# Half of the second group's expert rows gathered into their own space and added by VectorE

**Profiler page.** The page is one execution under the profiler, slowest core; times in us unless marked ns, Lnnn a source line. Parts: engine busy times, 40 slices in busy tenths (PEclk is TensorE's granted clock), DMA queues, the critical chain, the costliest instruction groups (busy, mean ns, idle before and its releaser), DMA issues.

```text
span 888.0 us, 19486 instructions
## 1 busy us (share of the span) xinstructions
PE 704.0 (79%) x4422; PEld 596.0 (67%) x4422; DVE 672.8 (76%) x1859; ACT 471.6 (53%) x1340; POOL 659.1 (74%) x516
## 2 busy tenths in 40 slices
PE   0425463005999999789999997999999999999996
PEld 0314342004888888678888886788888888888885
DVE  5789999002898887669888875788888888888884
ACT  2658786204899998879899898111112121111110
POOL 0277777777777776788888888888888888888860
PEclk9999999999999999989999999899999999999997
DMA  9722365824777877679898988333334433334330
GB/s 255 290 96 105 119 218 211 299 92 144 230 244 242 245 238 231 196 175 214 201 214 201 206 202 185 37 52 60 62 64 80 69 59 62 61 60 62 62 53 24
DMA packets 132227, 131.49 MB, mean 148 GB/s; under 512 B 16736, under 2 KB 121568, under 8 KB 132064
## 3 DMA queue, kind: packets, MB, share of 16 engines
q1 hardware_dynamic: 83040, 93.33, 35.2%
q0 software_dynamic: 49152, 37.78, 22.2%
HBM read 64.66 MB, written 66.39 MB: 148 GB/s over the span
## 4 chain that ended last, share of the span: by engine, by line
PE 42%; POOL 28%; issue 13%; DMA 7%; ACT 5%; SPq 3%; DVE 2%; ACTq 1%; DVEq 0%; POOLq 0%
POOL expert_rows L397 28%; PE bank L747 7%; PE ob L772 6%; PE bank L750 6%; DMA xin<-expert_rows 5%; PE kvb L720 3%; PE bank L736 3%; PE bank L730 2%; PE kvb L802 2%; PE ob L759 2%; PE kvb L674 2%; PE kvb L804 2%; PE bank L713 2%; PE bank L677 1%; PE ob L684 1%
## 5 line engine op out<-in xcount | busy, mean ns | idle before, releaser
L415 POOL DMA_INDIRECT xres<-expert_out,gidx x256 | 404.9, 1582 | 80.3 <-issue 77.5
L397 POOL DMA_INDIRECT expert_rows<-xr,sidx x256 | 254.0, 992 | 119.9 <-issue 81.4
L1064 DVE TENSOR_SCALAR glu<-kvb,wslot 128x256 f32<-128x256 f32 x192 | 92.7, 483 | 118.3 <-PE kvb L674 62.1
L667 PE MATMUL bank<-cst,xin 128*128 128x128 f32 x384 | 78.5, 288 | 68.2 <-DMA xin<-expert_rows 66.9
L522 ACT ACTIVATE yo<-ob,xin 128x128 f32<-128x128 f32 x384 | 125.1, 394 | 5.1 <-PE ob L684 2.8
L674 PE MATMUL kvb<-xT,wslot 128*128 128x256 f32 x384 | 118.2, 390 | 5.4 <-issue 4.8
L684 PEld LDWEIGHTS ob<-wslot,hid 128*128 128x128 f32 x768 | 111.9, 191 | 15.4 <-DVE hid L1077 4.5
L510 ACT ACTIVATE xT<-bank 128x256 f32<-128x256 f32 x192 | 80.0, 416 | 73.5 <-PE bank L667 65.9
L684 PE MATMUL ob<-wslot,hid 128*128 128x128 f32 x768 | 117.4, 276 | 0.5 <-DVE hid L1077 0.5
L677 PE MATMUL bank<-xT,wslot 128*128 128x256 f32 x384 | 115.6, 383 | 0.0
L504 ACT ACTIVATE wslot<-W 128x386 f32 x192 | 107.1, 559 | 1.0 <-ACT W L496 1.0
(11 more groups left out here) (151 smaller groups left out, 1291.7 us busy)
## 6 DMA issues: line engine op xcount, KB each, us to landing
xin<-expert_rows SPq DMA_DIRECT2D x192, 160.0 KB
expert_out<-yo SPq DMA_DIRECT2D x192, 128.0 KB
expert_rows<-zeros SPq DMA_DIRECT2D x66, 160.0 KB, 2.2
W<-weights SPq DMA_DIRECT2D x1, 6176.0 KB, 19.4
spill<-xc SPq DMA_DIRECT2D x16, 320.0 KB, 2.2
expert_rows<-xr,sidx POOLq DMA_INDIRECT x256
xres<-expert_out,gidx POOLq DMA_INDIRECT x256
xc<-spill SPq DMA_DIRECT2D x16, 256.0 KB, 3.1
```

Of the source, the lines that this page charges most:

```text
L397: pool.indirect_dma_start(out=xs[g][:, :], out_offset=bass.IndirectOffsetOnAxis(ap=sidx[:, n:n + 1], axis=0), in_=row(s * TPS + t, 0, ROW) ...
L415: pool.indirect_dma_start(out=xres[:, (s * TPS + t) * E:(s * TPS + t + 1) * E], out_offset=None, in_=yd[g][:, :], in_offset=bass.IndirectO ...
L667: m = pe.transpose(XTB[q % 2][:, i * P:(i + 1) * P], xin[q][:, i * ROW:i * ROW + E], ident)
L1064: TS(glu[u][:], GLB[u][:, 0:FT], wslot[q % BUFS][:, WROW - 2:WROW - 1], LIMIT, ALU.add, ALU.min).then_inc(glu_ready, 1)
```

**Timings so far.**

| what | value |
|---|---|
| time, median of three runs | 888.81 us |
| lowest to highest | 886.97 to 891.55 us |
| the profiled execution | 890.01 us |
| span of its profile | 888.0 us |
| mean granted TensorE clock, share of full speed | 0.987 |
| busy over the span: PE, DVE, ACT, POOL | 79%, 76%, 53%, 74% |
| busy from 840 to 860 us, of 20: PE, DVE, ACT, POOL | 20.00, 16.84, 3.81, 16.58 us |
| indirect gathers (L415) | 256, mean 1582 ns |
| starts of `finish` (L1188) in the last three sequences of the loop and after | 825.23, 845.25, 865.27 us |
| last `finish` starts | 884.56 us |

**Reference program.**

```python
x = L0_attn_x                                   # 16 x 512 x 128
xn = _layernorm(x, axis=-1)
x = x + linear_attention(xn, W_qkv, W_out) + ffn(xn, ...)

def ffn(x, ...):                                # returns x + experts
    t = _rmsnorm(x, norm_scale)
    vals, idx = jax.lax.top_k(t @ gate_w.T + gate_b, 4)
    w = jax.nn.softmax(vals, axis=-1)
    combine = zeros(T, 32).at[arange(T)[:, None], idx].add(w)
    h = _swiglu(einsum('th,efh->tef', t, w1) + b1)
    out = einsum('tef,ehf->th', h * combine[:, :, None], w2) + combine @ b2
    return x + out
```

**Modification.** For the second group of sequences, the gathers of choices 0 and 1 no longer add: they copy their rows into the space of `W`, which no tile reads any more. Choices 2 and 3 still add into `xres` by DMA. VectorE adds the two copies into `xres` with one 128x512 operation each, `add_part(s-1, .., 0)` after the first two products of `sequence(s)` and `add_part(s-1, .., 1)` right after `normalise(s-1)`; for the last sequence both stand ahead of its `normalise`. The first of them waits for all the gathers of the sequence, and `finish` waits for the second. To that end the VectorE loop over pairs of sequences becomes two loops, one without and one with the additions. GpSimd's waits between choices are as before.

```diff
--- before.py
+++ after.py
@@ -27,6 +27,7 @@
 TPS = L // P
 H, D = 16, 8
 NE, TOPK, FF = 32, 4, 128
+APART = 2
 GROUPS = 2
 GSEQ = SEQS // GROUPS
 FT = 256
@@ -187,7 +188,7 @@
         tab_step, cnt_done, tabT_done, pads_ready, tabs_ready, gidx_ready = sems(
             "tab_step cnt_done tabT_done pads_ready tabs_ready gidx_ready")
         pads_done = [sem(f"pads_done{g}") for g in range(GROUPS)]
-        (dummy_done,) = sems("dummy_done")
+        dummy_done, part_step = sems("dummy_done part_step")
         xs_loaded = [sem(f"xs_loaded{q}") for q in range(BODY)]
         ft_done, xT_ready, w_ready, g_done, l_done = sems("ft_done xT_ready w_ready g_done l_done")
         glu_ready, lin_ready, silu_ready = sems("glu_ready lin_ready silu_ready")
@@ -242,6 +243,10 @@
         def row(n, first, width):
 
             return xr[:, ds(n * ROW + first, width)]
+
+        def kept(s, k):
+
+            return W[:, ds((s - GSEQ) * (APART * L) + k * L, L)]
 
         def cols(buf, n, width):
             return buf[:, ds(n * width, width)]
@@ -408,15 +413,20 @@
                 for k in range(TOPK):
                     for u in range(2):
                         s = pair_of * 2 + u
+                        apart = g and k < APART
                         if pair_of or k:
                             pool.wait_ge(added[u], 16 * TPS * (pair_of * TOPK + k))
                         for t in range(TPS):
                             n = (s * TPS + t) * TOPK + k
-                            pool.indirect_dma_start(
-                                out=xres[:, (s * TPS + t) * E:(s * TPS + t + 1) * E], out_offset=None,
-                                in_=yd[g][:, :], in_offset=bass.IndirectOffsetOnAxis(ap=gidx[:, n:n + 1], axis=0),
-                                compute_op=ALU.add,
-                            ).then_inc(added[u], 16)
+                            where = bass.IndirectOffsetOnAxis(ap=gidx[:, n:n + 1], axis=0)
+                            if apart:
+                                pool.indirect_dma_start(
+                                    out=kept(s, k)[:, t * E:(t + 1) * E], out_offset=None, in_=yd[g][:, :],
+                                    in_offset=where).then_inc(added[u], 16)
+                            else:
+                                pool.indirect_dma_start(
+                                    out=xres[:, (s * TPS + t) * E:(s * TPS + t + 1) * E], out_offset=None,
+                                    in_=yd[g][:, :], in_offset=where, compute_op=ALU.add).then_inc(added[u], 16)
 
         kv4 = kvb[:, :, :].rearrange("p b (t c) -> p (b t) c", t=2)
         K_OUT, V_OUT = kv4[:, :, 0:E], kv4[:, :, E:2 * E]
@@ -1180,20 +1190,35 @@
                            dn[:, 1, t0:t1, :].unsqueeze(2).broadcast_to([P, t1 - t0, D, H]), ALU.mult)
                 i.then_inc(att_ready, 1)
 
-            def finish(s, u):
+            def finish(s, u, parts):
 
                 dve.wait_ge(o_done, ready(s))
-                dve.wait_ge(added[u], (s - u) * (16 * TPS * TOPK // 2) + 16 * TPS * TOPK)
+                if parts:
+                    dve.wait_ge(part_step, (s - GSEQ) * APART + APART)
+                else:
+                    dve.wait_ge(added[u], (s - u) * (16 * TPS * TOPK // 2) + 16 * TPS * TOPK)
                 dve.wait_ge(fin_stored[u], (s - u) * (16 // 2) + 16)
                 TT(fin[u][:], kvb[:, 1, :], cols(xres, s, L), ALU.add).then_inc(fin_step, 1)
 
-            def sequence(s, u, before, more):
+            def add_part(s, u, k):
+
+                if k:
+                    dve.wait_ge(part_step, (s - GSEQ) * APART + k)
+                else:
+                    dve.wait_ge(added[u], (s - u) * (16 * TPS * TOPK // 2) + 16 * TPS * TOPK)
+                TT(cols(xres, s, L), cols(xres, s, L), kept(s, k), ALU.add).then_inc(part_step, 1)
+
+            def sequence(s, u, before, more, parts=False):
                 outer(s, u, 0)
                 outer(s, u, 1)
+                if parts:
+                    add_part(s - 1, 1 - u, 0)
                 dve.wait_ge(kc_done, s + 1)
                 TT(pk, CB[:, :], qf[u][:], ALU.mult).then_inc(pk_ready, 1)
                 if before:
                     normalise(s - 1)
+                if parts:
+                    add_part(s - 1, 1 - u, 1)
                 dve.wait_ge(s_done, s + 1)
                 TT(sm[u][:, :, :], QB[:, 0:(TPS - 1) * OV].rearrange("p (t c) -> p t c", c=OV),
                    headmask.unsqueeze(1).broadcast_to([P, TPS - 1, OV]), ALU.mult).then_inc(sm_ready, 1)
@@ -1204,18 +1229,23 @@
                     if r < ROW_HALVES:
                         sum_row(s, r)
                     if before and r == 1:
-                        finish(s - 1, 1 - u)
+                        finish(s - 1, 1 - u, parts)
                     if r == HALVES - 3 and more:
                         featurize(s + 1, 1 - u)
 
             featurize(0, 0)
             sequence(0, 0, False, True)
-            with dve.Fori(0, SEQS // 2 - 1) as i:
+            with dve.Fori(0, GSEQ // 2) as i:
                 sequence(i * 2 + 1, 1, True, True)
                 sequence(i * 2 + 2, 0, True, True)
-            sequence(SEQS - 1, 1, True, False)
+            with dve.Fori(GSEQ // 2, SEQS // 2 - 1) as i:
+                sequence(i * 2 + 1, 1, True, True, True)
+                sequence(i * 2 + 2, 0, True, True, True)
+            sequence(SEQS - 1, 1, True, False, True)
+            for k in range(APART):
+                add_part(SEQS - 1, 1, k)
             normalise(SEQS - 1)
-            finish(SEQS - 1, 1)
+            finish(SEQS - 1, 1, True)
 
 
 def constants(np):
```

**Forecast.** The prediction took a TensorE-VectorE loop of 20.02 us per sequence to bound the attention. Sum: 888.8 + 4.2 (second addition) + 0.4 (extra loop's entry) = 893.4 us, range 889.3 to 896.5 us.

**Effect.** The edit hardly moved the run time (+0.49%).

| | before | after |
|---|---|---|
| time, median | 888.78 us (16 executions) | 892.74 us (16 executions) |
| ratio after / before | | 1.0049, 95% interval 1.0025 to 1.0072 |
| span of the profiled execution | 888.0 us | 893.6 us |
| mean granted clock | 0.987 | 0.987 |

The change makes the kernel slower by about 4 us: the medians differ by 3.96 us, and the ratio of 1.0049 is 4.4 us, between 2.2 and 6.4 us. The predicted time was 893.4 us. A slowdown of over 0.5% was given the largest chance, 52%, and one within 0.5% got 44%; the measured 0.49% lies just under that line, and its interval, 0.25% to 0.72%, on both sides of it.

The account below looks back on a forecast made before the run.

Parts of the forecast that it names:

- nothing waits for the gathers: GpSimd in the attention: a plain gather may cost less than 1592 ns, but no engine waits for it; gain 0.
- the first addition costs nothing: VectorE, ahead of the product with the column sums (L1194): the addition fits into 1.17 us of idle time; cost 0.
- the second addition costs 0.60 us in each of seven sequences: VectorE, just ahead of the mask (L1198) in the packed stretch: TensorE's products come 0.60 us later, sequences 9 to 15, 4.2 us.
- the idle time later in the sequence doesn't take the delay: VectorE's later waits in each sequence: the forecast let them absorb none of the 0.60 us, so the loop grows by it.
- the strongest way to no slowdown: Rival: VectorE's idle time, about 3 us of each 20, absorbs the delay; period stays, 889 us; within 0.5% got 44%.
- the period is a loop between TensorE and VectorE: Attention: the two engines, not GpSimd, set the 20.02 us period; TensorE waits 0.71 us in one sequence for VectorE's products.
- the entry of the second VectorE loop costs 0.4 us: VectorE, at the start of the extra loop: 0.4 us added, a guess that no profile row carries.
- the last sequence hides its own two additions: VectorE, last sequence: its two additions fall into the wait for the last column sums, with no term in the sum.

**Why the prediction was right.**

The main cause: one VectorE operation of 128x512 in each of the last seven sequences, the second addition, stands right behind the normalising in a stretch where VectorE has no idle time and TensorE later waits for it, and it lengthens each of these sequences from 20.02 to 20.62 us. With that operation alone left out, 20.02 us and 889.11 us came back (ratio to before 0.9988, 0.9969 to 1.0008).

**That nothing waits for the gathers: held.** The plain gathers took on average 1051 ns of GpSimd against 1573 ns for an adding one, and GpSimd's last gather started at 821.87 us where it had been 858.09 us. In the attention of the kernel before, no instruction of TensorE or VectorE was idle for a gather, so 36 us earlier bought nothing. A kernel with the additions and without any plain gather had the same 20.62 us as the full change and took 893.75 us. The Trainium skill, in "Perfetto Trace Analysis", section "DMA Instruction — SWDGE (GPSIMD)", says that the profiled end of such a DMA is that of making its descriptors, not of moving the data. By that, the saving seen is one of GpSimd's time; no run here separates the two, and neither is waited for.

**That the first addition costs nothing: held.** It stands before the product with the column sums, where VectorE was idle for 1.17 us and is now idle for 0.57 us. With it alone left in place, the period was that of before, 20.02 us.

**That the second addition costs 0.60 us in each of seven sequences, 4.2 us: held.** The traces give (863.94 - 740.24) / 6 = 20.62 us against (858.91 - 738.81) / 6 = 20.02 us for six sequences, and 26.25 against 25.65 us from the last product to the last `finish`: 4.20 us. The size is the time from one operation's start to the next one's, 0.60 us, not the 0.68 us that a row shows as its length. The Trainium skill, in "VectorE: DVE Perf Modes", section "The DRAIN you can't avoid", has the next operation wait until the pipeline is empty, and start earlier where it isn't held. The trace fits the second: an operation starts 0.08 us before the row of the one ahead ends. A sum by the rows' lengths would have been 7 x 0.68 = 4.8 us.

**That the idle time later in the sequence doesn't take the delay: held.** VectorE was idle for about 3 us in 20, and the strongest way to no slowdown was that these waits absorb it. They don't, because they are waits for TensorE, which had itself started later: its weight load at the first column-wise sum waits for VectorE's product and starts 8.88 us behind the product with the sums, where it was 8.28 us, and its matmuls are idle for 0.41 us in each sequence where they showed no idle time before. The waits for TensorE at L1162 (L1152 before) are 9.0 us over sequences 9 to 13 in both traces; the whole sequence moved. The only slack that did absorb anything lies before the product with the sums. With both additions put there the kernel took 891.09 us and the period was 20.23 us: VectorE's work as in the full change, 0.21 us of cost in a sequence instead of 0.60 us, and 1.33 us instead of 4.20 us from the product of sequence 8 to the last `finish`.

**That the period is a loop between TensorE and VectorE: held, but one row was misread.** The prediction has TensorE waiting for VectorE's products, 11.1 us over the rows before. Those are waits of the weight loads. The matmuls of the loop show no idle time before, and by them alone TensorE would seem to set the period by itself. The runs say otherwise: 0.60 us more on VectorE lengthened a sequence by 0.60 us, and with both additions ahead of the product an overrun of 0.19 us lengthened it by 0.21 us. So TensorE had no slack to take a delay of VectorE, whatever its busy time says.

**That the entry of the second VectorE loop costs 0.4 us: missed.** It was a guess. From the product of sequence 8 (720.23 us), in the first loop, to that of sequence 9 (740.24 us), in the second, it is 20.01 us, as before the change. The term is 0; without it the sum is 893.0 us, against 892.74 us measured.

**That the last sequence hides its own two additions: held.** They stand in a wait for TensorE, and from the last pass over the query rows to the normalising it is 877.08 - 874.92 = 2.16 us before and 882.71 - 880.55 = 2.16 us after.

The median moved by 3.96 us and the ratio's interval allows 2.2 to 6.4 us, so the times alone don't fix the size; the 4.20 us are the traces' figure. The profiled spans differ by more, 5.6 us, as 1.43 us lie ahead of the changed stretch, nearly all of it scatter between executions.

**What to carry to other kernels.**

Before moving work from one engine to another, look at what waits for the engine that is relieved: here GpSimd was busy for 74% of the span and no one waited for it, so making it quicker gave nothing. On the engine that takes the work, find the stretch between its last wait and the point where its partner waits for it. Work added there was paid in full here, 0.60 us in every turn of the loop, although the engine was idle for about 3 us elsewhere in that turn. Work put just ahead of a wait was free up to the length of that wait, and two operations of which the second waits for the first needed more room than twice one. A row of busy time doesn't show that an engine has slack or sets the pace alone: look at what its weight loads wait for too.

**What the runs showed of the hardware.**

- An indirect gather that copies kept GpSimd busy for 1051 ns on average and one that adds for 1573 ns, at the same 128 rows of 128 floats.
- VectorE operations of 128x512 on float32 started 0.60 us apart when the second didn't wait for the one directly ahead. An addition that read what the one directly ahead wrote and waited for its semaphore started 0.83 us behind it in the loop, and 0.73 us outside the loop. The runs don't tell the wait from the dependence, nor say why the loop differs. The Trainium skill, "VectorE: DVE Perf Modes", section "The DRAIN you can't avoid", says of a chain of copies that the semaphore after each costs nothing extra. The trace agrees for raising one: the operation behind an addition or product that raises its semaphore starts after 0.60 us. It was waiting for one just raised, with its data, that came with 0.13 to 0.23 us here.
- Going from one VectorE loop into the next took no extra time: 20.01 us across the boundary, 20.02 us inside a loop.
